# Row scores: TensorE transposes the score column read with stride zero, without VectorE's wide copy

### What does this kernel compute?

```python
x = x + _L0_xattn_ref(_layernorm(x), ctx_2048, mask, ...)
x = x + _L0_ffn_ref(_layernorm(x), w_router, ...)

# in _L0_ffn_ref, with B, T, D = hidden_states.shape
k = max(1, int(T * CAPACITY))                        # 16 of 128 rows
scores = jnp.einsum('btd,d->bt', hidden_states, w_router)
_, idx = jax.lax.top_k(scores, k)
idx = jnp.sort(idx, axis=-1)
...
output = hidden_states.at[b, idx].set(gated.reshape(B, k, D))
```

### What does the change do?

The copy, its semaphore and its buffer are taken out. The transpose waits for the score itself and reads the score column as 128 columns with stride zero.

```diff
-            score_wide = sb_in(st, "score_wide", [P, S])
...
-        score_spread = sem("score_spread")
...
                 dve.tensor_tensor_reduce(dot_junk[:], h_row[:], wr_row[:], 1.0, 0.0, ALU.mult,
                                          ALU.add, accum_out=score[:, 0:1]).then_inc(scored_row, 1)
-                dve.wait_ge(scored_row, b + 1)
-                dve.tensor_copy(score_wide[:], score[:, 0:1].to_broadcast([P, S])).then_inc(score_spread, 1)
...
             def spread_scores(b, rows_turned, bank=b_rank):
 
-                pe.wait_ge(score_spread, b + 1)
+                pe.wait_ge(scored_row, b + 1)
 
                 pe.wait_ge(xT_lo_done, rows_turned)
-                pe.transpose(bank[:, 0:S], score_wide[:], ident[:]).then_inc(score_turned, 1)
+                pe.transpose(bank[:, 0:S], score[:, 0:1].to_broadcast([P, S]), ident[:]).then_inc(score_turned, 1)
```

### What did one profiled run look like?

How to read it: one execution, slowest core, us unless ns; L and a number is a source line. 1 busy time by engine, 2 the same in 40 slices (tenths; PEclk the granted TensorE clock), 3 DMA queues, 4 the chain that set the end, 5 groups by cost and what they waited for, 6 DMA issues and landing times. The chain is left out here.

```text
span 807.2 us, 14089 instructions
## 1 busy us (share of the span) xinstructions
PE 755.4 (94%) x3664; PEld 625.9 (78%) x3664; DVE 603.7 (75%) x1065; ACT 535.0 (66%) x1850; POOL 598.3 (74%) x625
## 2 busy tenths in 40 slices
PE   6999986999999999999999999999777799989997
PEld 5888864888888888888888888888656577877886
DVE  4788765688998898898898899898657687844122
ACT  4544536787888888888888788788733355645340
POOL 2677764687888888888888888888847297657981
PEclk9999998999999999999999999999988899999999
DMA  7777753445545545545545444544525665323620
GB/s 255 218 213 224 223 179 106 105 98 127 131 112 133 134 103 137 137 106 130 134 118 128 126 122 121 136 116 112 149 94 201 209 196 172 118 88 102 209 82 27
DMA packets 126480, 113.61 MB, mean 141 GB/s; under 512 B 12464, under 2 KB 91696, under 8 KB 126448
## 3 DMA queue, kind: packets, MB, share of 16 engines
q1 hardware_dynamic: 125872, 111.40, 48.9%
q0 software_dynamic: 576, 1.84, 0.7%
HBM read 63.90 MB, written 17.30 MB: 101 GB/s over the span
## 5 line engine op out<-in xcount | busy, mean ns | idle before, releaser
L962 POOL TENSOR_TENSOR wp_lo<-raw,wp_hi 128x512 fp32r<-128x512 f32 x88 | 114.0, 1330 | 38.8 <-ACT wp_hi L1032 38.8
L1137 ACT ACTIVATE p_row<-s_row,neg_max 128x128 f32<-128x128 f32 x256 | 99.8, 394 | 23.0 <-DVE neg_max L1462 23.0
L1911 PE MATMUL b_y<-wo_hi,oT_hi 128*128 128x512 f32 x256 | 105.1, 410 | 6.6 <-DVE oT_lo L1347 6.6
L1913 PE MATMUL b_y<-wo_hi,oT_lo 128*128 128x512 f32 x256 | 102.5, 400 | 0.0
L1912 PE MATMUL b_y<-wo_lo,oT_hi 128*128 128x512 f32 x256 | 102.3, 399 | 0.0
L1911 PE MATMUL b_q<-wq_hi,xT_hi 128*128 128x512 f32 x244 | 95.8, 393 | 0.0
L1912 PE MATMUL b_q<-wq_lo,xT_hi 128*128 128x512 f32 x244 | 95.4, 391 | 0.0
L1913 PE MATMUL b_q<-wq_hi,xT_lo 128*128 128x512 f32 x244 | 95.1, 390 | 0.0
L910 POOL TENSOR_TENSOR pT_lo<-raw,pT_hi 128x512 fp32r<-128x512 f32 x62 | 80.6, 1300 | 18.5 <-ACT pT_hi L1032 17.3
L1052 ACT ACTIVATE sq_junk<-q_row 128x128 bf16<-128x128 f32 x256 | 75.1, 295 | 6.7 <-DVE q_row L1433 6.7
L1144 ACT ACTIVATE p_row<-p_row,p_inv 128x128 f32<-128x128 f32 x248 | 78.7, 388 | 0.5
(11 more groups left out here) (378 smaller groups left out, 2287.5 us busy)
## 6 DMA issues: line engine op xcount, KB each, us to landing
raw<-raw SPq DMA_DIRECT2D x248, 64.0 KB, 2.2
raw<-q_nrm SPq DMA_DIRECT2D x120, 64.0 KB, 2.2
q_in<-q_nrm SPq DMA_DIRECT2D x120, 64.0 KB, 2.2
cx<-in_ctx_dram SPq DMA_DIRECT2D x16, 256.0 KB, 3.2
raw<-in_L_xattn_Wq_dram SPq DMA_DIRECT2D x16, 256.0 KB, 3.1
raw<-in_L_xattn_Wo_dram SPq DMA_DIRECT2D x16, 256.0 KB, 3.4
v_store<-v_out SPq DMA_DIRECT2D x16, 256.0 KB, 3.3
k_store<-k_tr SPq DMA_DIRECT2D x64, 64.0 KB, 2.0
```

What stands on the lines that cost most here:

```text
L962: last = pool.tensor_tensor(wp_lo[n % NSLOT][:, c, :], raw[RAW_OF[n]][:, c, :], wp_hi[n % NSLOT][:, c, :].bitcast(fp32), ALU.subtract)
L1137: e = act.activation(place, row, ACT.Exp, bias=neg_max[:, h:h + 1], accum_out=p_sum[:, h:h + 1])
L1911: pe.matmul(dst, left[0], right[0], start=start, stop=False)
L1913: return pe.matmul(dst, left[1], right[0], start=False, stop=stop)
```

### How long did it take before?

| What | Value |
|---|---|
| time, median of 3 runs | 809.82 us (808.22 to 810.36) |
| time of the profiled execution | 809.07 us |
| its span in the profile | 807.2 us |
| TensorE, matmuls | 755.4 us busy, 94% |
| TensorE, weight loads (beside the matmuls) | 625.9 us, 78% |
| VectorE | 603.7 us, 75% |
| ScalarE | 535.0 us, 66% |
| GpSimd | 598.3 us, 74% |

### Did it help?

The kernel needs nearly the same time, 0.34% less.

| | before | after |
|---|---|---|
| time, median of 12 runs each | 809.89 us (807.26 to 811.70) | 807.14 us (805.29 to 808.35) |
| profiled execution | 809.07 us, span 807.2 us | 805.29 us, span 803.4 us |
| its mean granted TensorE clock | 0.980 | 0.986 |
| PE busy | 755.4 us | 752.7 us |
| DVE busy | 603.7 us | 595.8 us |

The ratio of after to before is 0.9966, with a 95% interval from 0.9953 to 0.9979. That is 0.34% less, or about 2.8 us with an interval from 1.7 to 3.8 us. The forecast was 1.2 us.

What follows compares the result with a forecast made beforehand. The prediction took a full TensorE to bound the attention's loop, and VectorE's copy to hold TensorE up behind it. From 809.8 us it took 1.1 and 0.1 us, giving about 808.6 us, range 806.8 to 810.2 us.

Steps and rivals of the forecast that it cites:

- TensorE's wait at batch 14: Behind the attention's loop, TensorE idles 4.02 us until VectorE's copy ends; everything from there should begin about 1.1 us earlier.
- The 0.1 us taken off for the signal: At batch 14, deducted from the copy's 1.17 us for the signal that now comes straight from the score.
- The fourteen copies made in the loop: In the attention's loop, VectorE's copies of 0.226 us lie beside a full TensorE and are worth nothing to the end time.
- The transpose at equal cost with stride zero: Transposes keep their 128x128 form and 0.27 us; equal cost for a stride-zero source was an assumption no row shows.
- The way to a slower kernel at 813.0 us: TensorE takes the stride-zero source at half speed: sixteen transposes cost 4.4 us more against 1.2 us gained.
- The last copy: Its transpose runs behind a whole projection and VectorE's weight split fills the time before the rank: at most 0.1 us gained.
- faster by over 0.3%: Outcome for the whole kernel's time, given chance 0.11, beside 0.83 for within 0.3% and 0.06 for slower by over 0.3%.

### Why the prediction held in its range and was short in its size

The kernel went from 809.89 to 807.14 us, 2.75 us less (ratio 0.9966, interval 0.9953 to 0.9979). The main cause is one wait, 1.2 us, the largest part that the traces establish. Behind the attention's loop TensorE stood idle for 4.02 us until VectorE's copy of batch 14's scores was done; with the change it stands idle for 2.80 us, 1.2 us less. With that one batch alone turned from the column, the idle time was 2.81 us and the kernel took 806.92 us against 808.98 us before. With every batch but that one turned so, the idle time stayed at 4.0 us; that kernel took 807.16 us all the same, so the times alone do not show which part carries how much, and the sizes below come from the traces. With the change whole and the copy made but not read, it was 2.80 us again: the wait counted, and VectorE's 1.19 us did not.

Point by point:

- **TensorE's wait at batch 14, forecast at 1.1 us: right.** It measured 1.2 us in every kernel that took the wait away. On balance nothing of it was given back up to the end: in a second trace of the changed kernel, which was late from its start on, the matmuls lay 1.88 us behind those of the kernel before ahead of this wait, 0.69 us just behind it and 0.75 us at the end. The 0.1 us taken off for the signal was wrong: TensorE goes on 0.10 us behind what it waits for in either kernel (592.12 to 592.22 us before; 590.10 to 590.20 us after).
- **The fourteen copies made in the loop, forecast as worth nothing: this step failed.** The prediction read a TensorE that is busy for all 60.00 us of a stretch as one that nothing holds up. But the matmuls are pipelined, and a late start hides in their row. The weight loads' row showed it: before, a weight load waited about 0.2 us for VectorE's oT_lo 11 times between 205 and 566 us, 2.3 us in all, and the matmuls behind it started some 0.05 us late each time. Without the copies VectorE was done in time, no such wait was left, and the loop ran 0.5 us shorter. With the copies put back, unread, all 11 waits came back, and the loop was within 0.05 us of the kernel before. The term is 0.5 us where the forecast had zero.
- **The transpose at equal cost with stride zero: right.** It took a median of 273 ns from the wide copy and 273 ns from the column in the loop. The way to a slower kernel at 813.0 us rested on its doubling, and did not come about.
- **The last copy, forecast at 0.1 us at most, as its transpose stands behind a whole projection and VectorE reaches the rank then in either case: right for one case of two.** When the projection runs at the lower clock, as it did in the kernel before, the rank comes 0.13 us sooner. When it runs at full speed the transpose comes early, and the rank is held by VectorE alone: by the copy and the weight split behind it if the copy is made (argued from VectorE's order, as no run has the copy and a fast projection), by the split alone if not. It then comes 1.23 us sooner (3.46 us from score to rank before; 2.23 us after), and as TensorE stands idle for 2.1 us until VectorE has done what follows the rank, these 1.23 us are felt at TensorE. That second case was not forecast; it occurred in two traces of eight. With only that batch changed the kernel took 809.06 us against 809.05 us, with an interval from 1.4 us less to 1.1 us more, which is too wide to show either size.
- **The sum.** 1.2, 0.5 and 0.1 us make 1.8 us, at the near end of the measured interval of 1.7 to 3.8 us. A second trace of the changed kernel, with the projection at the lower clock as before, agrees: it is 1.88 us shorter from 215 us to the end. The other 0.9 us of the median is not settled. The first pair of profiled executions shows 0.6 and 1.6 us for two stretches that ran at the lower clock before and not after. To keep the 1.6 us took both the projection at full speed, which the change does not bring, and the missing last copy. The mean clock over 12 runs was 0.9817 and 0.9813 for the change, against 0.9809 over 35 runs of the kernel before. At 0.45 us for each 0.001, as those 35 runs show, that is 0.1 to 0.3 us. The rest may be the spread of the runs, which is 2 to 6 us wide for one kernel, and is open.

The predicted range, 806.8 to 810.2 us, held the 807.14 us, near its lower end. The chance of 0.11 given to "faster by over 0.3%" was low for a change whose median moved by 0.34%.

### What carries over to other kernels?

A copy that only spreads a column can be left to the reader's access pattern, and what that is worth is found where the copy ends a wait, not where it adds to a busy share: one copy in sixteen carried 1.2 us here. Before a wholly busy TensorE is taken as a limit, ask its weight loads what they waited for; 11 short waits there cost 0.5 us while the matmul row showed 60.00 of 60.00 us. And compare the lower-clock stretches of two traces before their difference is put down to a change: two of them stood for 0.6 and 1.6 us in one pair of traces here, and they move from run to run.

### What did the runs show of the hardware?

The same copy of a column over 128 columns took 0.226 us fourteen times and 1.17 us twice. The two long ones are the two that run beside a GpSimd addition of two tensors of 128x512 f32, and they end with it. In the kernel before:

```profile
590.26 1.77 POOL L887 TENSOR_TENSOR x<-x,h_row 128x512 f32<-128x512 f32 x1 [1.44 <-DVE h_row L1499]
...
592.12 0.19 POOL L968 TENSOR_SCALAR f_ms<-f_ss 128x1 f32<-128x1 f32 x1
```

The addition ends at 592.03 us and the copy, begun at 590.95 us, at 592.12 us. In the other case they end at 612.24 and 612.32 us, and in the kernel that makes batch 14's copy without reading it at 590.30 and 590.39 us: each time 0.08 or 0.09 us later. None of the fourteen short copies runs inside a GpSimd operation; eleven of them end just as one begins. So by these rows four fifths (0.94 of 1.17 us) of what the wait for batch 14's copy cost came from the neighbour; no run moved the addition away to test it. Not every VectorE instruction is held up: in the kernel after, the low half of the probabilities, read from the bank `b_pT`, takes its usual 0.68 us from 590.02 us on, inside the addition:

```profile
589.44 1.79 POOL L885 TENSOR_TENSOR x<-x,h_row 128x512 f32<-128x512 f32 x1 [2.40 <-DVE h_row L1497]
```

That GpSimd and VectorE share their interfaces to the on-chip memory, with contention for VectorE instructions in a two-port mode or with two inputs there, is what the Trainium skill says in "GPSIMD Engine Reference", section 1 (Specifications); this case's trace agrees in that a copy beside GpSimd's addition took 1.17 us against 0.226 us, but no row tells in which mode the copy ran.

The granted clock drops for a stretch, and products of 512 columns then follow each other at 0.43 us instead of 0.23 us; the mean of 0.57 over the 4 us from 583 us on in the kernel before stands for the lower of its two levels, 1.2 of 2.4 GHz, in most of that time. Where such a stretch falls is not fixed: behind an idle time of 2.41 us, the same projection ran with it in six of the eight traces and without it in two, and the changed kernel, traced twice, has one trace of each kind. The Trainium skill, "TensorE: Matmul & The Clock Gate", Part 1, calls the number of slow matmuls at the start of a kernel run-variable for one and the same kernel; the traces here show the like in the middle of one.
